# A decoder of two layers: tile stages cut into four and five streams with tile distances of their own, and the first layer's shared experts and the structural bias beside the scatter

## The edit

The first stage is cut into four streams: Q (queries, keys, rope, values, scores of self attention), P (softmax, outputs, projection, norms), C (cross attention) and G (gate). In round r a call written `at[n]` works on tile r - n, and each engine has its own list of such calls in its own order; the indices differ between engines too. Q has the four banks of one half, P two, C one and G one, and buffers that pass from stream to stream have two or three copies. The second stage is cut in the same way into five: A (combining the experts' outputs, norms), S (self attention), F (feed-forward), C (cross attention, with the second half on the tile before) and E (experts). Both use one `in_step` list of rounds, 24 and 22 long. `keep_warm` is gone. The shared experts of layer 0 leave the first stage and run in the dispatch phase, after the search, on TensorE, ScalarE and VectorE while GpSimd issues the scatters; the structural bias is computed there too, for eight sequences at a time, from ids loaded in the dispatch, instead of once a tile in the second stage. The loads of layer 1's expert weights move from the dispatch to the experts' phase, since the ids lie in their place. Four bias rows no longer go through a matmul with a row of ones: they are folded into other rows ahead or added by VectorE. The matmuls that spread the routing weights use 64 rows each instead of 128, in pairs of upper and lower rows into two banks.

```diff
...
-        first_rounds(nc, k, s, [(Turn(lanes[r % 2], r) if r < TILES else None,
-                                 Turn(lanes[(r - 1) % 2], r - 1) if r else None) for r in range(TILES + 1)])
+        s, gs = FirstSems(k.sems), GateSems(k.sems[FirstSems.used:])
+        first_rounds(nc, k, s, gs)
...
-        second_rounds(nc, k, s, [(r if r < TILES else None, r - 1 if 0 < r <= TILES else None,
-                                  r - 2 if r > 1 else None) for r in range(TILES + 2)], out)
+        second_rounds(nc, k, s, out)
...
-             (k.sb2[:, :], A["L1_ffn_sb2"]),
+             (k.sb2[:, :], A["L1_ffn_sb2"].rearrange("e d -> (e d)").partition_broadcast(E1)),
...
+            link = Chain(dve, s.link)
+            for n in range(2):
+                link(dve.tensor_tensor(k.b2_exp1[:, :], k.b2_exp1[:, :], k.sb2[:, n * D:(n + 1) * D], ALU.add))
+            dve.wait_ge(s.bo_ps, 1)
+            dve.tensor_tensor(k.bo1, k.bo1, k.bank[0][0][0:1, 0:D], ALU.add)
...
+AHEAD = 3
+class Run:
+    def __init__(self, tile):
+        self.step, self.lane, self.turn = tile // LANES, tile % LANES, tile % AHEAD
+        self.u, self.n, self.freed = tile, tile + 1, max(tile - AHEAD + 1, 0)
     def tile(self, ap):
-        return cut(ap, D)[:, self.t * LANES + self.l, :]
+        return cut(ap, D)[:, self.step * LANES + self.lane, :]
+def in_step(lags):
+    return [[Run(r - lag) if 0 <= r - lag < TILES else None for lag in range(lags + 1)] for r in range(TILES + lags)]
...
+def first_buffers(k):
+    c = Carver(k.half[0], k.half[1], k.little[0])
+    q, p, b, g = [Buffers() for _ in range(4)]
+    q.ra, q.rb, q.qkT, q.xT = c(2048), c(2048), c(2048), c(D)
+    q.v = [c(1024) for _ in range(2)]
+    q.s = [c(1024) for _ in range(2)]
+    p.pT, p.oT, p.o1T = c(1024), c(1024), c(D)
+    p.x1 = [c(D) for _ in range(AHEAD)]
+    b.cT, b.x1T, b.qk, b.vB, b.pBT = c(D), c(D), c(2 * D), c(D), c(D)
+    g.x2T = c(D)
+    for x in (p, b):
+        x.y, x.st, x.mv, x.ve, x.rstd = c(D), c(6), c(2), c(1), c(1)
+    p.mx, p.rsum = c(16), c(16)
+    b.mx, b.nmx, b.sm, b.rs = c(1), c(1), c(1), c(1)
+    g.pr, g.sc, g.m8, g.i8, g.i8f, g.gmx, g.gsum = c(16), c(16), c(8), c(8).bitcast(U32), c(8), c(1), c(1)
+    q.bank, p.bank, b.bank, g.bank = k.bank[0], k.bank[1][0:2], k.bank[1][2], k.bank[1][3]
+    return q, p, b, g
...
+    if at[4]: q_rotated(at[4], 2)
+    if at[4]: q_rotated(at[4], 3)
+    if at[6]: p_rstd_a(at[6])
+    if at[6]: p_rstd_b(at[6])
+    if at[8]: c_rstd(at[8])
+    if at[3]: q_rotated(at[3], 0)
+    if at[3]: q_rotated(at[3], 1)
...
+        if c > 1 and Q_.u:
+            pe.wait_ge(s.masked, 2 * Q_.u + c - 3)
...
+    if at[1]: q_values(at[1], 0)
+    if at[5]: c_queries(at[5])
+    if at[6]: g_logits(at[6])
+    if at[3]: p_outputs(at[3])
+    if at[5]: c_scores(at[5])
+    if at[1]: q_turned_back(at[1], 0)
+    if at[3]: p_first(at[3])
+    if at[1]: q_values(at[1], 1)
+    if at[3]: p_second(at[3])
+    if at[5]: c_turn(at[5])
+    if at[1]: q_turned_back(at[1], 1)
+    if at[5]: c_outputs(at[5])
+    if at[1]: q_turned_back(at[1], 2)
+    if at[1]: q_turned_back(at[1], 3)
+    if at[4]: c_context(at[4])
+    if at[1]: q_scores(at[1], 0)
+    if at[1]: q_scores(at[1], 1)
+    if at[0]: q_turned(at[0])
+    if at[4]: c_keys_values(at[4])
+    if at[0]: q_queries_keys(at[0], 0)
+    if at[0]: q_queries_keys(at[0], 1)
+    if at[5]: g_turned(at[5])
+    if at[0]: q_queries_keys(at[0], 2)
+    if at[0]: q_queries_keys(at[0], 3)
+    if at[4]: c_turned(at[4])
+    if at[2]: p_turn(at[2], 0)
+    if at[2]: p_turn(at[2], 1)
...
+    if at[5]: c_reciprocal(at[5])
+    if at[6]: g_choice(at[6], 0)
+    if at[1]: q_rotate(at[1], 3)
+    if at[3]: p_stats(at[3])
+    if at[3]: p_residual(at[3])
+    if at[5]: c_residual(at[5])
+    if at[3]: p_normed(at[3])
+    if at[2]: p_shift(at[2])
+    if at[1]: q_masked(at[1], 0)
+    if at[1]: q_masked(at[1], 1)
+    if at[5]: c_normed(at[5])
+    if at[2]: p_sums(at[2])
+    if at[2]: p_scaled(at[2])
+    if at[6]: g_choice(at[6], 1)
+    if at[0]: q_rotate(at[0], 0)
+    if at[0]: q_rotate(at[0], 1)
+    if at[5]: g_logits(at[5])
+    if at[0]: q_rotate(at[0], 2)
+    if at[4]: c_max(at[4])
+    if at[5]: g_top(at[5])
...
+FIRST_LAGS = 8
...
+def load_ids(sp, k, s, keys, g):
+    for f, name in enumerate(IDS):
+        src = k.A[name].rearrange("(g b) s -> g (b s)", g=BIAS_GROUPS)[g].partition_broadcast(P)
+        sp.dma_start(keys.field(g, f).bitcast(I32), src).then_inc((s.even_ids_in, s.odd_ids_in)[g % 2], 16)
+def structural_bias(dve, link, k, keys, g, part, s):
+    if not part:
+        if g:
+            dve.wait_ge(s.bias_done, g)
+        dve.wait_ge(s.ids_cast, g + 1)
+    bias = cut(k.bias_all[:, g * 512:(g + 1) * 512], SEQ)
+    t1, t2 = cut(keys.t1, SEQ), cut(keys.t2, SEQ)
+    def key(f):
+        return cut(keys.field(g, f), SEQ)
+    def query(f):
+        at = f * BATCH + g * 8
+        return along(k.qid_all[:, at:at + 8], SEQ)
+    if part == 0:
+        dve.tensor_tensor(bias, key(ENTITY), query(ENTITY), ALU.is_equal)
+        link(dve.scalar_tensor_tensor(t1, key(EDGE), 0.0, along(keys.q_edge[:, g * 8:g * 8 + 8], SEQ),
+                                      ALU.not_equal, ALU.max))
+        link(dve.tensor_tensor(t2, key(TIME), query(TIME), ALU.is_equal))
+    elif part == 1:
+        link(dve.scalar_tensor_tensor(bias, t1, 1.5, bias, ALU.mult, ALU.add))
+        dve.tensor_tensor(t1, key(KIND), query(KIND), ALU.is_equal)
+        link(dve.scalar_tensor_tensor(bias, t2, 0.5, bias, ALU.mult, ALU.add))
+    elif part == 2:
+        dve.tensor_tensor(t2, key(FIELD), query(FIELD), ALU.is_equal)
+        link(dve.scalar_tensor_tensor(bias, t1, 0.8, bias, ALU.mult, ALU.add))
+        dve.scalar_tensor_tensor(t1, key(FIELD), 0.0, along(keys.q_pad[:, g * 8:g * 8 + 8], SEQ), ALU.is_equal, ALU.add)
+    else:
+        link(dve.tensor_tensor(bias, bias, t2, ALU.add))
+        link(dve.tensor_scalar(keys.t1, keys.t1, -3e38, 10.0, ALU.mult, ALU.mult))
+        dve.tensor_tensor(bias, bias, t1, ALU.add).then_inc(s.bias_done, 1)
...
+def shared_tensor(pe, k, s, lanes):
+    def turned(i):
+        pe.transpose(lanes[i % LANES].turned[:, 0:P], cut(k.x2_all[:, :], D)[:, i, :], k.ident).then_inc(s.x2T_ps, 1)
+    def hidden(i):
+        b = lanes[i % LANES]
+        pe.wait_ge(s.x2T_done, i + 1)
+        if i >= LANES:
+            pe.wait_ge(s.g_done, i - LANES + 1)
+        for bank, w_in, ready in ((b.h1, k.sw1, s.h1_ps), (b.h3, k.sw3, s.h3_ps)):
+            for m in range(4):
+                w = slice(m * P, (m + 1) * P)
+                mm = pe.matmul(bank[:, w], w_in[:, w], b.x2T, start=True, stop=True)
+            mm.then_inc(ready, 1)
+    def outputs(i):
+        b = lanes[i % LANES]
+        pe.wait_ge(s.g_done, i + 1)
+        if i >= LANES:
+            pe.wait_ge(k.r_done, i - LANES + 1)
+        else:
+            pe.wait_ge(s.slots_done, 1)
+        for m in range(4):
+            w = slice(m * P, (m + 1) * P)
+            mm = pe.matmul(b.out[:, 0:P], b.g[:, w], k.sw2[:, w], start=(m == 0), stop=(m == 3))
+        mm.then_inc(k.sh_ps, 1)
+    for i in range(LANES):
+        turned(i)
+    hidden(0)
+    for i in range(TILES):
+        if i + 1 < TILES:
+            hidden(i + 1)
+        if i + LANES < TILES:
+            turned(i + LANES)
+        outputs(i)
+def cast_ids(act, s, keys, g):
+    act.wait_ge((s.even_ids_in, s.odd_ids_in)[g % 2], 16 * 5 * (g // 2 + 1))
+    act.activation(keys.ids(g), keys.ids(g).bitcast(I32), ACT.Copy).then_inc(s.ids_cast, 1)
+def shared_scalar(act, k, s, lanes, keys):
+    def turned(i):
+        b = lanes[i % LANES]
+        act.wait_ge(s.x2T_ps, i + 1)
+        act.activation(b.x2T, b.turned[:, 0:P], ACT.Copy).then_inc(s.x2T_done, 1)
+    load_table(act, k, ACT.Silu)
+    for i in range(LANES):
+        turned(i)
+    for i in range(TILES):
+        b = lanes[i % LANES]
+        if i >= LANES:
+            act.wait_ge(s.g_done, i - LANES + 1)
+        act.wait_ge(s.h1_ps, i + 1)
+        act.activation(b.g1, b.h1[:, :], ACT.Silu).then_inc(s.silu_done, 1)
+        if i + LANES < TILES:
+            turned(i + LANES)
+        if i in (BIAS_PARTS + 1, 2 * BIAS_PARTS + 1):
+            cast_ids(act, s, keys, i // BIAS_PARTS + 1)
+def shared_gate(dve, s, lanes, i):
+    b = lanes[i % LANES]
+    dve.wait_ge(s.h3_ps, i + 1)
+    dve.wait_ge(s.silu_done, i + 1)
+    dve.tensor_tensor(b.g, b.g1, b.h3[:, :], ALU.mult).then_inc(s.g_done, 1)
+def shared_residual(dve, k, lanes, i):
+    dve.wait_ge(k.sh_ps, i + 1)
+    dve.scalar_tensor_tensor(cut(k.r_all[:, :], D)[:, i, :], lanes[i % LANES].out[:, 0:P], 0.5,
+                             cut(k.x2_all[:, :], D)[:, i, :], ALU.mult, ALU.add).then_inc(k.r_done, 1)
...
-    loads += [(k.w1_exp1.rearrange("p (e h) -> p e h", h=H1), A["L1_ffn_w1"].rearrange("e d h -> d e h")),
-              (cut(k.w2_exp1, D), A["L1_ffn_w2"].rearrange("(m e) h d -> (e h) m d", e=EPB)),
```

(216 more changed lines are left out.)

1247 lines of the change are left out of this document (578 added, 669 removed).

## The computation

```python
# x: 32 x 64 x 128 f32, so 2048 tokens of 128; sixteen tiles of 128 tokens (two sequences each)
x = ln(x + L0_attn(x))      # 16 heads of 64, rope, causal; relu(o @ W_o1) @ W_o2, layer norm, gamma
x = ln(x + L0_xattn(x, ctx))        # one head of 128 over 64 keys
x = ln(x + L0_ffn(x))       # 16 experts, top 2, capacity 320 tokens; plus mean of 2 shared swiglu experts
x = ln(x + L1_attn(x))      # x + attn(ln(x)), then + W2 gelu(W1 ln(x)); 16 heads of 8, rope, causal
x = ln(x + L1_xattn(x, ctx, ids))   # 16 heads of 8; scores + bias(ids)
x = ln(x + L1_ffn(x))       # 64 experts of 32, top 8, all computed; plus 2 shared experts
# bias = eq(field) + eq(entity) + 0.5 eq(time) + 0.3 eq(kind) + 0.5 eq(kind) + 1.5 has_edge; -inf where field is 0
```

## Baseline

| what | us |
|---|---|
| measured, median of 3 (1461.46 to 1471.31) | 1470.3 |
| the profiled execution's own time | 1466.24 |
| its span in the trace | 1464.2 |
| busy over the span: PE, PEld | 1033.5, 823.3 |
| busy over the span: DVE, ACT, POOL | 881.6, 560.7, 303.1 |
| last VectorE instruction of the dispatch, at | 641.4 |
| the 32 scatters on GpSimd, from and to | 642.4, 683.2 |
| first instruction of the experts, at | 698.1 |

### Profiler output for the unedited kernel

The page is one execution under the profiler, slowest core; times in us unless marked ns, Lnnn a source line. Parts: engine busy times, 40 slices in busy tenths (PEclk is TensorE's granted clock), DMA queues, the critical chain, the costliest instruction groups (busy, mean ns, idle before and its releaser), DMA issues. The chain is left out here.

```text
span 1464.2 us, 21846 instructions
## 1 busy us (share of the span) xinstructions
PE 1033.5 (71%) x8319; PEld 823.3 (56%) x8319; DVE 881.6 (60%) x2549; ACT 560.7 (38%) x1401; POOL 303.1 (21%) x329
## 2 busy tenths in 40 slices
PE   1777787777778763110884578888888888888877
PEld 0465665556566552100663466666666777676666
DVE  0556666655666655630112577778787878777773
ACT  0243443444344341000232354444445555455543
POOL 1211112221111210035001122222222222222111
PEclk9998889988888985555997588898999989898989
DMA  8000000000000005403111000000000000000100
GB/s 275 1 1 1 1 2 1 1 1 1 1 1 2 1 1 168 90 4 84 27 32 44 4 14 15 12 15 15 10 13 12 15 16 15 15 15 15 12 3 4
DMA packets 39250, 35.18 MB, mean 24 GB/s; under 512 B 4470, under 2 KB 34240, under 8 KB 38766
## 3 DMA queue, kind: packets, MB, share of 16 engines
q1 hardware_dynamic: 33760, 26.98, 7.2%
q0 software_dynamic: 2048, 2.78, 1.1%
q10 hardware_dynamic: 3342, 4.06, 0.9%
HBM read 26.77 MB, written 8.45 MB: 24 GB/s over the span
## 5 line engine op out<-in xcount | busy, mean ns | idle before, releaser
L480 POOL TENSOR_TENSOR work<-work 128x512 f32<-128x512 f32 x64 | 81.5, 1277 | 263.6 <-DVE work L706 263.6
L402 POOL TENSOR_TENSOR work<-work,table 128x1 f32<-128x1 f32 x96 | 53.4, 556 | 356.2 <-DVE work L397 356.2
L631 ACT ACT_TABLE_LOAD x81 | 103.9, 1283 | 1.4
L413 DVE SCALAR_TENSOR_TENSOR work<-bank,table 128x512 f32<-128x512 f32 x64 | 42.7, 688 | 79.1 <-PE bank L529 74.6
L449 ACT ACTIVATE work<-bank 128x512 f32<-128x512 f32 x96 | 52.5, 596 | 84.6 <-PE bank L442 84.6
L1020 DVE TENSOR_TENSOR small<-small,bank 128x320 f32<-128x320 f32 x16 | 7.8, 488 | 123.6 <-ACT small L1074 123.6
L1308 PE MATMUL bank<-work,early 128*128 128x128 f32 x512 | 73.5, 288 | 7.8 <-ACT work L1455 7.8
L442 PE MATMUL bank<-table,work 128*128 128x128 f32 x384 | 54.6, 289 | 31.1 <-POOL work L434 16.3
L1455 ACT ACTIVATE work<-bank,vec 128x128 f32<-128x128 f32 x256 | 73.2, 424 | 0.1
L1308 PEld LDWEIGHTS bank<-work,early 128*128 128x128 f32 x512 | 65.2, 199 | 13.2 <-ACT work L1455 11.1
L518 PE MATMUL bank<-table,work 128*128 128x128 f32 x256 | 40.9, 296 | 39.7 <-DVE work L706 38.4
(11 more groups left out here) (311 smaller groups left out, 2731.8 us busy)
## 6 DMA issues: line engine op xcount, KB each, us to landing
work<-in_itok_BxS SPq DMA_DIRECT2D x80, 64.0 KB, 4.8
work<-in_L_ffn_ew SPq DMA_DIRECT2D x2, 2048.0 KB
x_slots<-work SPq DMA_DIRECT2D x1, 2560.0 KB, 10.1
y_slots<-work SPq DMA_DIRECT2D x16, 128.0 KB, 1.8
early<-in_L_attn_W_qkv ACTq DMA_DIRECT2D x1, 1536.0 KB
early<-in_sel SPq DMA_DIRECT2D x1, 1024.0 KB
out<-x_all SPq DMA_DIRECT2D x16, 64.0 KB, 1.5
sw<-in_L_ffn_sw ACTq DMA_DIRECT2D x3, 256.0 KB
```

Source lines behind the costliest of these rows:

```text
L402: pool.tensor_tensor(b.rstd, b.ve, k.minus_half, ALU.pow).then_inc(rstd_ready, 1)
L480: pool.tensor_tensor(front.b.ra[:, w], front.b.ra[:, w], front.b.rb[:, w], ALU.add).then_inc(s.roped, 1)
L631: act.activation(k.table_load[:, n:n + 1], k.minus_half, function)
```

## On the chip

Change in run time: -17.5%.

The changed kernel takes 1208.77 us (median of 4; the kernel before 1468.09 beside it): the ratio is 0.825, 95% interval 0.823 to 0.827. The forecast was 1325 us with a range of 1265 to 1390. The kernel is 259 us faster, where 145 were forecast.

A forecast was written before the change was run, and what follows sets the result against it. The prediction took waits of in-order engines on each other, with no engine full, to bound both stages. It summed 1470 - 105 (first stage) + 35 (dispatch) - 75 (second stage) = 1325 us, with 1265 to 1390 for 8 in 10.

The forecast's parts named there:

- Direction and bound: Both tile stages: no engine is full, waits of in-order engines bound a round; faster by over 1% at 0.88.
- The shared experts, the warming and the bias go: Shared experts (5.1 us) and warming (2.0) leave TensorE's first-stage round; the bias group (4.7) leaves VectorE's second-stage round.
- A round of 30 us goes to 22.5: First stage: four streams over more tiles fill waits; sixteen rounds save 120 us, filling and emptying cost 15: 105 less.
- A round of 40 us goes to 34: Second stage: less work and fewer waits; sixteen rounds save 95 us, filling gives 20 back: 75 less.
- 90 to 95 us of shared experts, the experts begin 35 us later: Dispatch: shared experts need 82 us of TensorE, 90 to 95 at a slow clock, where scatter and loads took 57.
- The way to slower: Both stages: each round waits once along a chain through all streams, rounds stay 30 and 40 us, 1550 us; chance 0.08.
- The three terms: Whole kernel: 105 us less in the first stage, 35 more in the dispatch, 75 less in the second stage.

## Afterwards

### Why the prediction was wrong in size

The main cause of the 259 us is where each call stands in the engines' orders, together with the tile it works on. With the new kernel's calls put back into the old order and distances, and the same work, banks and scatter phase, it took 1508.7 us, 300 more than 1208.8, and slower than the kernel before. The distances alone gave nothing (1549.1 us). With them, moving TensorE's transposition of the probabilities behind a later tile's first projections, with the calls that hang on it, took 54 us out of the first stage.

- **Direction and bound: right.** The prediction said that no engine was full and that waits of in-order engines on each other set the rounds. In the first stage the old order has a round of 31.4 us with all its work, 31.5 with the shared experts and the warming left out, and 32.0 in the new kernel; only added warming made it longer (34.2).
- **"The shared experts, the warming and the bias go": nearly right as amounts, but their part in the gain was not told apart.** The prediction left 16.6 us of TensorE's work in a round of the first stage and 26 of VectorE's in the second; 16.3 and 27.2 were measured. Left out of the old kernel, this work gave nothing: both stages became 2 and 18 us longer, as most of it had filled waits and the granted clock fell from 0.89 to 0.80 and 0.84. It pays only behind the new order: there the same matmuls and the same bias, put back, cost 56 and 78 us.
- **"A round of 30 us goes to 22.5", 105 us for the first stage: the term was too small.** The prediction took the old round from eight tiles in 240 us. Tiles followed one another after 31.4 us there and after 20.3 now, 11.1 less and not 7.5. VectorE is busy for 82% between 150 and 300 us; the estimate had left it idle for a fifth. Filling and emptying took back 28 us, more than the 15 charged, and the stage still gained 138.2.
- **"A round of 40 us goes to 34", 75 us for the second stage: the largest error.** The round went from 38.9 to 29.8 us, filling took back 11 instead of 20, and the stage gained 126.1. VectorE is busy for 91%: the waits that the estimate left in are almost all filled. The prediction had no term for the clock either: TensorE's work, 28.5 us a round by its count, took 25.7, at a granted clock of 1.00 instead of 0.89.
- **"90 to 95 us of shared experts, the experts begin 35 us later": mis-sized.** The phase took 58.9 us instead of 56.6, and the experts' phase 5.0 more. The price of 5.1 us a tile came from matmuls behind a wait in the old round, at a granted clock of 0.50 (1.2 GHz): eight instructions in 2.05 us, when the same shape took 1.16 us later in that round at 1.00. Back to back they cost 3.0 us a tile. It was an error to add a slow clock on top of a price that already had it.
- **The way to slower, a wait once a round along a chain through all streams, rounds of 30 and 40 us and 1550 us in all: near in number, partly by luck.** With new distances and the old places the kernel took 1549.1 us, with rounds of 32.0 and 40.1. But what held the first stage's round was a ring between two engines' queues and not a chain through all streams, and the 35 us that the forecast put on the scatter phase were 4.0. The new order avoids the ring.

The three terms missed by 33, 51 and 33 us in the same direction, and only the 5 us of the experts' phase stands against them. What stays open is how much of the new second stage's gain is the clock and how much the filled waits: no run held one and moved the other, and none left the work out of the old rounds while the clock stayed up.

### What to carry to other kernels

- When engines wait on each other in a round, look for the ring: a wait at the head of one in-order queue, behind which stands the work that the other engine will wait for next. More tiles in flight did not open it (1549 us); moving the waiting calls behind a later tile's projections took 54 us from one stage. Then look which queue the wait has gone to: there it was ScalarE's.
- Work that fills such a wait is free, and taking it out gained nothing here until the waits were filled; first the order, then the work. Price it in the new place, not in the old: the same matmuls took 5.1 us a tile behind a wait and 3.0 back to back.
- In the second stage the fullest engine needs 27 us for a tile, the old round was 39 us, and an order with a round of 30 us exists; a forecast should give that case real weight.

### What the runs showed of the hardware

Fewer matmuls can mean a slower clock for those that stay. In the first stage with the old order the granted clock was 0.89 (150 to 450 us); with the shared experts and the warming left out of rounds of the same length it was 0.80, and with more warming 0.94. The kernel before, 302 to 312 us, in stretches of 2 us:

```profile
core 0: us, PE busy (x) PEld busy (x) DVE busy (x) ACT busy (x) POOL busy (x), PEclk, DMA share, GB/s
302.00:304.00 2.00, 0.49 (x2) 0.30 (x2) 0.98 (x4) 0.06 (x1) 0.12 (x1) 0.83 0.00 0
304.00:306.00 2.00, 0.77 (x3) 0.48 (x3) 1.51 (x3) 0.28 (x1) 0.42 (x1) 0.50 0.00 0
306.00:308.00 2.00, 2.00 (x11) 2.00 (x10) 1.60 (x4) 0.77 (x1) 0.00 (x0) 0.50 0.00 0
308.00:310.00 2.00, 2.00 (x11) 2.00 (x11) 1.62 (x3) 1.97 (x6) 0.00 (x0) 0.50 0.00 0
310.00:312.00 2.00, 2.00 (x19) 2.00 (x19) 1.86 (x7) 0.68 (x3) 0.00 (x0) 0.97 0.00 0
```

TensorE was mostly idle, the clock fell to 0.50 (1.2 GHz), and it rose again only after the engine had been busy. The Trainium skill (TensorE: Matmul & The Clock Gate, "What's actually happening") states the two levels and that recent activity chooses between them; the trace agrees, with 2.05 and 1.16 us for the same eight instructions.

A small VectorE operation can take five times its time beside GpSimd. VectorE in the second stage of the kernel after:

```profile
930.60 0.16 DVE L1951 RECIPROCAL work<-work 128x1 f32<-128x1 f32 x1
930.79 1.18 DVE L1952 TENSOR_TENSOR work<-work 128x64 f32<-128x64 f32 x1
```

and GpSimd:

```profile
929.99 1.89 POOL L450 TENSOR_TENSOR work<-work 128x1024 f32<-128x1024 f32 x1 [1.89 <-DVE work L446]
```

The operation on 64 elements, 225 ns in the kernel before, has a median of 1172 ns and ends when GpSimd's ends (931.97 and 931.88). The Trainium skill (SBUF — State Buffer, "SBUF: two separate sides") says that a VectorE operation with two SBUF inputs and a GpSimd operation that reads SBUF lock a shared port pair for the whole of the one that started first. By that rule, the trace agrees. It costs 0.95 us a round in a stage where VectorE is busy for 91%.

The order of the calls decides which operations meet. In the first stage of the kernel before:

```profile
323.09 1.27 POOL L480 TENSOR_TENSOR work<-work 128x512 f32<-128x512 f32 x1 [0.71 <-DVE work L706]
```

```profile
323.37 1.15 DVE L723 TENSOR_TENSOR small<-small,gamma 128x128 f32<-128x128 f32 x1
```

This product has a median of 1142 ns there and of 1146 ns in the new kernel with the old order. With the new order, where it no longer falls beside GpSimd, it takes 292 ns.
